# GpSimd instead of ScalarE makes the high part of each x chunk

## The chip, the cores and the metric

The kernel runs on one core of a Trainium2 chip. The metric is the device time of one execution in microseconds (us). The median of three runs of the kernel before is 881.4 us (878.78 to 881.92).

## The reference

Cross-attention of image tokens x (4 x 2048 x 640) with a context of 128 tokens (120 text tokens and 8 image-prompt tokens), 20 heads of 32 features, in float32:

```python
q = _split_heads(hidden_states @ w_q, HEADS)
k = _split_heads(text @ w_k, HEADS)
v = _split_heads(text @ w_v, HEADS)
out_text = _merge_heads(_sdpa(q, k, v))
mask_ip = _ip_mask(bbox, B, S, hidden_states.dtype)
out_ip = _merge_heads(_sdpa(q, k_ip, v_ip, mask=mask_ip))
out = (out_text + IP_SCALE * out_ip) @ w_out + b_out + residual
```

The two softmaxes (over 120 text keys, and over 8 image-prompt keys with a mask) are separate; their results are added, projected, and the input is added back.

## The kernel before

**Numbers.** TensorE multiplies tiles of type float32r. To keep float32 accuracy each operand is split into a high part (the value copied into a float32r tile) and a low part (the value minus the high part), and each product is made of three matmuls: high x low, low x high, high x high. So every x chunk, weight, query and attention tile needs a copy and a subtraction.

**Tiling.** x is stored transposed (features in partitions). There are 16 tiles of 512 tokens (TILES, index t), and 5 groups of 4 heads each (G = 5, index g). A unit is one tile and one group: 80 units (UNITS), u = 5t + g. An x chunk is 128 features x 512 tokens; a tile has 5 of them, numbered c = 5t + k.

**The main loop.** All engines run their own program over the iterations i = 0 to 82, ordered by hand; semaphores join them. In iteration i TensorE makes `project(i)` (15 matmuls of 128x512, reading the five x chunks of the tile in order), `output(i - 8)` (15 matmuls), `value(i - 3)` (probabilities times values) and `score(i)`. ScalarE makes the exponentials of unit i - 1 (`exps`, 16 of 128x120), between them `q_high(i)`, then `ip_exps`, then the high parts of the x chunks (`split_x`, line 658), in iterations 6 and 7 the high parts of the output weights (`split_wo`, 3 and 2 tiles), and last `att_high(i - 3)`. VectorE makes the row maxima of the scores of unit i - 1 (`read_scores`: top and ip_s), two block transposes (`turn`) of unit i - 2, `q_low(i)`, `finish` of the output, `reciprocals` (shares), `wo_low` in iterations 6 and 7, and `att_low(i - 3)`. GpSimd makes `scale_probs(i - 2)` (line 901, small, and line 906, twice 128x960), `ip_shift(i - 1)` (line 893) and `x_low` (line 912).

`score(i)` waits until all exponentials of unit i - 1 are done, since they read the same PSUM banks. `project` needs both parts of an x chunk from the first iteration of a tile (g = 0) on.

**When x is split.** `split_at(i)` names the chunks that are split in iteration i = 5t + g: none for g = 0, chunk 0, 1 and 2 of the next tile for g = 1, 2 and 3, and chunks 3 and 4 for g = 4. `x_raw` holds two chunks; SyncE's `load_x(c)` waits until the low part of chunk c - 2 is done, and is issued one iteration ahead of the split, behind the 8 block transfers of `move_blocks` (line 333), and ahead of `store` and `load_residual`. `x_hi` and `x_lo` are rings of 8 chunks: a place is free when the projections of its old tile have read it (`x_used` or `q_mm`). Before, ScalarE waits for the load and for the ring place, and GpSimd for the high part.

The first five chunks (tile 0) are split in a preamble by `split_first_x` and a loop on GpSimd, which the change leaves alone.

Of the kernel before, what the change touches and what calls it, by code (L numbers as in the profile page):

```python
# [10 lines left out]
ACT = mybir.ActivationFunctionType  # L11
# [9 lines left out]
G = HEADS // J  # L21
# [9 lines left out]
XRING = 8  # L31
# [5 lines left out]
def wait(engine, sem, value):  # L37

    if value > 0:
        engine.wait_ge(sem, value)  # L40
# [7 lines left out]
def attention(nc, ctx, xT, ctxT, boxes, gx, gy, ident, wq, wk, wv, wkip, wvip, wo, bo, outT):  # L48
# [4 lines left out]
    def sb(name, shape, dt=F32, where=None):  # L53
        return (where or ctx).enter_context(nc.sbuf_tensor(name, shape, dt))

    def sem(name):
        return ctx.enter_context(nc.semaphore(name))
# [5 lines left out]
    x_raw = sb("x_raw", [P, 2, W])  # L63
    x_hi = sb("x_hi", [P, XRING, W], F32R)
# [92 lines left out]
    x_loaded = [sem(f"x_loaded{i}") for i in range(2)]  # L157
# [7 lines left out]
    q_mm, x_used, score_mm, pv_mm, out_mm = sem("q_mm"), sem("x_used"), sem("score_mm"), sem("pv_mm"), sem("out_mm")  # L165
    q_hi_done, x_hi_done, att_hi_done = sem("q_hi_done"), sem("x_hi_done"), sem("att_hi_done")
# [16 lines left out]
    def raw_place(kind, k):  # L183
        return raw[:, raw_use(kind, k) % RAWS, :]
# [32 lines left out]
    def is_unit(u):  # L217
        return 0 <= u < UNITS

    def split_at(i):  # L220

        t, g = divmod(i, G)
        if t + 1 >= TILES or i < 0 or g == 0:
            return []
        return [(t + 1) * G + k for k in ({1: (0,), 2: (1,), 3: (2,), 4: (3, 4)}[g])]

    def wo_at(i):

        return {OUT - 2: (0, 1, 2), OUT - 1: (3, 4)}.get(i, ())

    with nc.Block() as block:
# [350 lines left out]
        def _(act):  # L582
# [62 lines left out]
            def split_wo(k):  # L645
                act.wait_ge(wo_loaded, 16 * G)
                nc.scalar.activation(wo_hi[:, k, :], wo_raw[:, k, :], ACT.Copy).then_inc(wo_hi_done, 1)

            def split_x(c):
                act.wait_ge(x_loaded[c % 2], 16 * ((c - G) // 2 + 1))  # L650
                if c >= XRING:

                    old = c - XRING
                    if old % G < G - 1:
                        act.wait_ge(x_used, (G - 1) * (old // G) + old % G + 1)
                    else:
                        act.wait_ge(q_mm, G * (old // G) + G)
                nc.scalar.activation(x_hi[:, c % XRING, :], x_raw[:, c % 2, :], ACT.Copy).then_inc(x_hi_done, 1)  # L658

            def q_high(u):  # L660
                act.wait_ge(q_mm, u + 1)
                wait(act, score_mm, u)
                nc.scalar.activation(q_hi[:, :], q_bank[:, :], ACT.Copy).then_inc(q_hi_done, 1)  # L663

            def exps(u, j):
                act.wait_ge(scores_read, 2 * u + j // 2 + 1)
                if j % 2 == 0:
                    wait(act, turned, 2 * (u - 2) + j // 2 + 1)
                for rt in range(RT):
                    at = rt * KEYS  # L670
                    last = nc.scalar.activation(probs[:, u % 2, j, rt, 0:TEXT], s_bank[:, j, at:at + TEXT], ACT.Exp,  # L671
                                                bias=top[:, u % 2, j, rt:rt + 1],
                                                accum_out=sums[:, 0, j * RT + rt:j * RT + rt + 1])
                last.then_inc(exp_done, 1)

            def ip_exps(u):
                act.wait_ge(ip_sub_done, u + 1)
                if u:

                    act.wait_ge(scaled, 3 * (u - 1) + 1)  # L680
                nc.scalar.activation(ip_e[:, :, :], ip_x[:, :, :], ACT.Exp).then_inc(ip_exp_done, 1)

            def att_high(u):
                t, g = divmod(u, G)
                act.wait_ge(pv_mm, u + 1)
                if u == G:

                    act.wait_ge(wo_lo_done, G)
                wait(act, out_mm, G * (t - 1))
                nc.scalar.activation(by_half(att_part(t, 0, g)), by_row_tile(pv_bank), ACT.Copy).then_inc(att_hi_done, 1)  # L690

            prepare()
            for i in range(LAST):
                s = i - SCORED
                if is_unit(s):
                    exps(s, 0)
                    exps(s, 1)
                if is_unit(i):
                    q_high(i)
                if is_unit(s):  # L700
                    exps(s, 2)
                    exps(s, 3)
                    ip_exps(s)
                for c in split_at(i):
                    split_x(c)
                for k in wo_at(i):
                    split_wo(k)
                if is_unit(i - VALUED):
                    att_high(i - VALUED)
# [178 lines left out]
        @block.gpsimd  # L888
        def _(pool):
            def ip_shift(u):  # L890
                pool.wait_ge(ip_top_done, u + 1)
                wait(pool, ip_exp_done, u)
                nc.gpsimd.tensor_tensor(ip_x[:, :, :], ip_s[:, :, :, :].rearrange("p j r n -> p (j r) n"),
                                        ip_top[:, :].unsqueeze(2).to_broadcast([P, RT * J, IP]),
                                        ALU.subtract).then_inc(ip_sub_done, 1)

            def scale_probs(u):
                slot = u % 2
                pool.wait_ge(shares_done, u + 1)
                wait(pool, turned, 2 * (u - 1))  # L900
                nc.gpsimd.tensor_tensor(probs[:, slot, :, :, TEXT:].rearrange("p j r n -> p (j r) n"), ip_e[:, :, :],  # L901
                                        shares[:, slot, 1, :].unsqueeze(2).to_broadcast([P, RT * J, IP]),
                                        ALU.mult).then_inc(scaled, 1)
                for half in range(2):
                    part = probs[:, slot, 2 * half:2 * half + 2, :, 0:TEXT].rearrange("p j r n -> p (j r) n")
                    nc.gpsimd.tensor_tensor(part, part,  # L906
                                            shares[:, slot, 0, 8 * half:8 * half + 8].unsqueeze(2).to_broadcast([P, 8, TEXT]),
                                            ALU.mult).then_inc(scaled, 1)

            def x_low(c):  # L910
                pool.wait_ge(x_hi_done, c + 1)
                nc.gpsimd.tensor_tensor(x_lo[:, c % XRING, :], x_raw[:, c % 2, :], x_hi[:, c % XRING, :].bitcast(F32),  # L912
                                        ALU.subtract).then_inc(x_lo_done, 1)

            def ctx_low(k):
                pool.wait_ge(ctx_hi_done, k + 1)
                nc.gpsimd.tensor_tensor(ctx_lo[:, k, :], raw_place("ctx", k)[:, 0:B * TEXT], ctx_hi[:, k, :].bitcast(F32),
                                        ALU.subtract).then_inc(ctx_lo_done, 1)

            for k in range(CK):  # L920
                ctx_low(k)
            for c in range(G):
                pool.wait_ge(x_hi_done, c + 1)
                nc.gpsimd.tensor_tensor(x_lo[:, c, :], raw_place("x", c)[:, 0:W], x_hi[:, c, :].bitcast(F32),
                                        ALU.subtract).then_inc(x_lo_done, 1)
            for i in range(LAST):
                if is_unit(i - TURNED):
                    scale_probs(i - TURNED)
                if is_unit(i - SCORED):
                    ip_shift(i - SCORED)  # L930
                for c in split_at(i):
                    x_low(c)


# [35 lines left out]
```

## Time and profile before

| | |
|---|---|
| median of the runs | 881.4 us (878.78 to 881.92) |
| profiled execution, device time | 878.04 us |
| its span, first to last instruction | 875.7 us |
| TensorE busy | 846.7 us, 97% |
| VectorE busy | 667.3 us, 76% |
| ScalarE busy | 619.0 us, 71% |
| GpSimd busy | 458.7 us, 52% |
| mean granted TensorE clock | 0.988 |
| DMA queue q1, share of 16 engines | 75.3% |
| chain that ended last | TensorE 86%, ScalarE 5%, VectorE 4%, DMA 3% |

Times in rows are microseconds from the start of the span, unless a column says ns. PE is TensorE's matmul, PEld its weight load, DVE is VectorE, ACT ScalarE, POOL GpSimd and SPq the DMA issue on SyncE. A matmul row can last longer than the step to the next matmul, since matmuls are pipelined; what counts is the distance of their starts. A row of a timeline that ends in "[0.69 <-DMA x_raw<-xT]" says that the engine was idle for 0.69 us ahead of the instruction, and what ended that.

### The profile page before, as it was taken

The numbers are of one execution on the slowest core, as the hardware profiler recorded it, in microseconds if no ns is written. First come the engines' busy times: TensorE is split into PE (matmuls) and PEld (weight loads), VectorE is DVE, ScalarE is ACT, GpSimd is POOL, SyncE is SP. The second block draws the span as 40 slices with busy tenths as digits, with TensorE's granted clock in tenths as the row PEclk, the third lists the DMA queues.
The fourth block names the chain that finished last, engine by engine and source line by source line (L and its number), as shares of the span: only waits on it lengthen the run. The fifth ranks groups of instructions, "written<-read, shape, count | busy, mean of one in ns | idle before, by whom it ended". The sixth has DMA issues, their size and how long they took to land.

```text
span 875.7 us, 25421 instructions
## 1 busy us (share of the span) xinstructions
PE 846.7 (97%) x9274; PEld 662.4 (76%) x9274; DVE 667.3 (76%) x1057; ACT 619.0 (71%) x2929; POOL 458.7 (52%) x412
## 2 busy tenths in 40 slices
PE   7999878999999999999999999999999999999997
PEld 6798656777777777777777777777777777777775
DVE  4575768878888888778878888887788788888862
ACT  5426767778777767776787777777767877776740
POOL 5303654655565566556555655665565556556430
PEclk9999978999999999999999999999999999999999
DMA  9793794777887788777877787777787778777675
GB/s 322 256 323 85 166 233 108 194 198 190 204 219 195 193 197 204 202 182 193 208 207 190 206 205 207 182 193 197 203 207 185 203 188 207 178 204 170 161 190 176
DMA packets 83667, 173.74 MB, mean 198 GB/s; under 512 B 17272, under 2 KB 25688, under 8 KB 83288
## 3 DMA queue, kind: packets, MB, share of 16 engines
q1 hardware_dynamic: 83544, 172.14, 75.3%
q8 instruction: 73, 1.20, 0.6%
q14 instruction: 50, 0.41, 0.2%
HBM read 62.63 MB, written 24.90 MB: 100 GB/s over the span
## 4 chain that ended last, share of the span: by engine, by line
PE 86%; ACT 5%; DVE 4%; DMA 3%; SPq 2%; issue 1%; ACTq 0%; DVEq 0%
PE s_bank L502 13%; PE q_bank L476 11%; PE q_bank L477 10%; PE q_bank L478 10%; PE o_bank L534 9%; PE o_bank L535 9%; PE o_bank L536 9%; PE pv_bank L518 9%; ACT probs L671 4%; SPq L333 2%; DMA by_key<-blocks 1%; DVE top L811 1%; DMA x_raw<-xT 1%; DVE wo_lo L800 1%; DVE wq_lo L777 1%
## 5 line engine op out<-in xcount | busy, mean ns | idle before, releaser
L671 ACT ACTIVATE probs<-s_bank,top 128x120 f32<-128x120 f32 x1280 | 445.8, 402 | 178.0 <-DVE ip_s L813 178.0
L671 ACT ACTIVATION_READ_ACCUMULATOR probs<-s_bank,top 128x1 f32 x1280 | 317.4, 248 | 0.0
L906 POOL TENSOR_TENSOR probs<-probs,shares 128x960 f32<-128x960 f32 x160 | 285.3, 1805 | 0.0
L912 POOL TENSOR_TENSOR x_lo<-x_raw,x_hi 128x512 fp32r<-128x512 f32 x75 | 95.8, 1286 | 261.4 <-ACT x_hi L658 261.4
L837 DVE STREAM_TRANSPOSE blocks<-probs 128x1024 f32<-128x1024 f32 x160 | 197.6, 1235 | 7.2 <-POOL probs L906 7.0
L811 DVE TENSOR_REDUCE top<-s_bank 128x8 f32<-128x960 f32 x160 | 184.2, 1151 | 9.8 <-PE s_bank L502 3.0
L476 PE MATMUL q_bank<-x_lo,wq_hi 128*128 128x512 f32 x400 | 169.2, 423 | 0.0
L477 PE MATMUL q_bank<-x_hi,wq_lo 128*128 128x512 f32 x400 | 160.5, 401 | 0.0
L478 PE MATMUL q_bank<-x_hi,wq_hi 128*128 128x512 f32 x400 | 160.1, 400 | 0.0
L502 PEld LDWEIGHTS s_bank<-keys,q_hi 32*128 32x128 f32 x2560 | 107.3, 188 | 40.8 <-issue 40.8
L502 PE MATMUL s_bank<-keys,q_hi 32*128 32x128 f32 x2560 | 126.5, 278 | 7.9 <-ACT probs L671 7.9
L843 DVE TENSOR_TENSOR q_lo<-q_bank,q_hi 128x512 fp32r<-128x512 f32 x80 | 55.3, 692 | 56.5 <-ACT q_hi L663 56.5
L476 PEld LDWEIGHTS q_bank<-x_lo,wq_hi 128*128 128x128 f32 x400 | 76.4, 191 | 21.0
L502 PE MATMUL s_bank<-keys,q_lo 32*128 32x128 f32 x1280 | 91.3, 272 | 0.0
L478 PEld LDWEIGHTS q_bank<-x_hi,wq_hi 128*128 128x128 f32 x400 | 76.6, 191 | 18.8
L477 PEld LDWEIGHTS q_bank<-x_hi,wq_lo 128*128 128x128 f32 x400 | 76.8, 192 | 15.2
L856 DVE SCALAR_TENSOR_TENSOR out_sb<-o_bank,bias,residual 128x512 f32<-128x512 f32 x75 | 56.1, 748 | 40.1 <-PE o_bank L536 40.1
L534 PE MATMUL o_bank<-att_even,wo_hi 128*128 128x512 f32 x200 | 78.3, 392 | 0.0
L535 PE MATMUL o_bank<-att_even,wo_lo 128*128 128x512 f32 x200 | 78.3, 391 | 0.0
L536 PE MATMUL o_bank<-att_even,wo_hi 128*128 128x512 f32 x200 | 77.8, 389 | 0.0
L901 POOL TENSOR_TENSOR probs<-ip_e,shares 128x128 f32<-128x128 f32 x80 | 33.9, 424 | 73.8 <-DVE shares L829 73.8
L535 PE MATMUL o_bank<-att_odd,wo_lo 128*128 128x512 f32 x175 | 68.5, 391 | 0.0
(118 smaller groups left out, 1255.2 us busy)
## 6 DMA issues: line engine op xcount, KB each, us to landing
by_key<-blocks SPq DMA_DIRECT2D x640, 128.0 KB, 2.5
x_raw<-xT SPq DMA_DIRECT2D x76, 256.0 KB, 3.3
residual<-xT SPq DMA_DIRECT2D x75, 256.0 KB, 3.6
outT<-out_sb SPq DMA_DIRECT2D x75, 256.0 KB, 3.4
raw<-wk SPq DMA_DIRECT2D x8, 320.0 KB, 4.8
raw<-wv SPq DMA_DIRECT2D x8, 320.0 KB, 6.4
raw<-wkip SPq DMA_DIRECT2D x8, 320.0 KB, 3.5
raw<-wvip SPq DMA_DIRECT2D x8, 320.0 KB, 8.4
```

Of the source, the lines that this page charges most:

```text
L476: nc.tensor.matmul(q_bank[:, :], wq_hi[:, k, cols], x_lo[:, c % XRING, :], start=k == 0, stop=False)
L477: nc.tensor.matmul(q_bank[:, :], wq_lo[:, k, cols], x_hi[:, c % XRING, :], start=False, stop=False)
L478: last = nc.tensor.matmul(q_bank[:, :], wq_hi[:, k, cols], x_hi[:, c % XRING, :], start=False, stop=k == G - 1)
L502: last = nc.tensor.matmul(s_bank[:, j, cols], q[feats, cols], keys[feats, part, g, :], start=n == 0, stop=n == 2)
L534: nc.tensor.matmul(bank[:, :], wo_hi[:, k, cols], att_part(t, 1, k), start=k == 0, stop=False)
L535: nc.tensor.matmul(bank[:, :], wo_lo[:, k, cols], att_part(t, 0, k), start=False, stop=False)
L536: last = nc.tensor.matmul(bank[:, :], wo_hi[:, k, cols], att_part(t, 0, k), start=False, stop=k == G - 1)
L671: last = nc.scalar.activation(probs[:, u % 2, j, rt, 0:TEXT], s_bank[:, j, at:at + TEXT], ACT.Exp, bias=top[:, u % 2, j, rt:rt + 1], accum ...
L811: nc.vector.tensor_reduce(top[:, u % 2, heads, :], bank[:, :, :, 0:TEXT], AX_X, ALU.max, negate=True)
L837: nc.vector.transpose(blocks[:, slot, :, :, at, :].rearrange("p l h i q -> p i (l h) q"), probs[:, slot, 2 * half:2 * half + 2, :, :].rear ...
L906: nc.gpsimd.tensor_tensor(part, part, shares[:, slot, 0, 8 * half:8 * half + 8].unsqueeze(2).to_broadcast([P, 8, TEXT]), ALU.mult).then_in ...
L912: nc.gpsimd.tensor_tensor(x_lo[:, c % XRING, :], x_raw[:, c % 2, :], x_hi[:, c % XRING, :].bitcast(F32), ALU.subtract).then_inc(x_lo_done, 1)
```

## The change

GpSimd makes the high part of the x chunks of tiles 1 to 15 itself and then the low part. ScalarE's function `split_x` and its calls go away; GpSimd's `x_low` becomes `split_x`, which takes over the waits for the load and for the ring place, copies, waits for its own copy by semaphore, and subtracts. The number, order and place of the chunks in GpSimd's program stay as they were.

```diff
-            def split_x(c):
-                act.wait_ge(x_loaded[c % 2], 16 * ((c - G) // 2 + 1))
-                if c >= XRING:
-
-                    old = c - XRING
-                    if old % G < G - 1:
-                        act.wait_ge(x_used, (G - 1) * (old // G) + old % G + 1)
-                    else:
-                        act.wait_ge(q_mm, G * (old // G) + G)
-                nc.scalar.activation(x_hi[:, c % XRING, :], x_raw[:, c % 2, :], ACT.Copy).then_inc(x_hi_done, 1)
-
...
-                for c in split_at(i):
-                    split_x(c)
...
-            def x_low(c):
+            def split_x(c):
+                pool.wait_ge(x_loaded[c % 2], 16 * ((c - G) // 2 + 1))
+                if c >= XRING:
+
+                    old = c - XRING
+                    if old % G < G - 1:
+                        pool.wait_ge(x_used, (G - 1) * (old // G) + old % G + 1)
+                    else:
+                        pool.wait_ge(q_mm, G * (old // G) + G)
+                nc.gpsimd.tensor_copy(x_hi[:, c % XRING, :], x_raw[:, c % 2, :]).then_inc(x_hi_done, 1)
                 pool.wait_ge(x_hi_done, c + 1)
                 nc.gpsimd.tensor_tensor(x_lo[:, c % XRING, :], x_raw[:, c % 2, :], x_hi[:, c % XRING, :].bitcast(F32),
                                         ALU.subtract).then_inc(x_lo_done, 1)
...
                 for c in split_at(i):
-                    x_low(c)
+                    split_x(c)
```

## Rows read from the trace of the kernel before

**Rows 1.** The page, part 1: busy time and share of each engine.

```profile
PE 846.7 (97%) x9274; PEld 662.4 (76%) x9274; DVE 667.3 (76%) x1057; ACT 619.0 (71%) x2929; POOL 458.7 (52%) x412
```

**Rows 2.** Busy time by stretch: length, busy of each engine, clock, DMA share, GB/s.

```profile
124.40:134.40 10.00, 8.99 (x90) 6.78 (x91) 7.59 (x10) 4.53 (x15) 6.88 (x4) 0.50 0.87 212
141.40:144.70 3.30, 3.30 (x26) 2.70 (x22) 3.12 (x4) 1.26 (x3) 3.30 (x3) 0.50 0.47 103
...
153.46:828.20 674.74, 674.39 (x7704) 522.00 (x7700) 543.24 (x841) 515.14 (x2517) 384.64 (x350) 1.00 0.77 196
```

**Rows 3.** Timeline of TensorE: start, length, instruction; first matmuls of projections.

```profile
153.46 0.51 PE L476 MATMUL q_bank<-x_lo,wq_hi 128*128 128x512 f32 x1
...
452.53 0.50 PE L476 MATMUL q_bank<-x_lo,wq_hi 128*128 128x512 f32 x1
...
455.44 0.40 PE L476 MATMUL q_bank<-x_lo,wq_hi 128*128 128x512 f32 x1
...
828.23 0.50 PE L476 MATMUL q_bank<-x_lo,wq_hi 128*128 128x512 f32 x1
```

**Rows 4.** Groups by line, ScalarE and GpSimd: busy, mean ns, idle before.

```profile
L658 ACT ACTIVATE x_hi<-x_raw 128x512 fp32r<-128x512 f32 x75 | 51.4, 727 | 1.0 <-DMA x_raw<-xT 1.0
...
L906 POOL TENSOR_TENSOR probs<-probs,shares 128x960 f32<-128x960 f32 x160 | 285.3, 1805 | 0.0
L912 POOL TENSOR_TENSOR x_lo<-x_raw,x_hi 128x512 fp32r<-128x512 f32 x75 | 95.8, 1286 | 261.4 <-ACT x_hi L658 261.4
...
L893 POOL TENSOR_TENSOR ip_x<-ip_s,ip_top 128x128 f32<-128x128 f32 x80 | 33.0, 412 | 41.1 <-DVE ip_top L819 39.7
```

**Rows 5.** The page, part 6: the x loads, KB, median us to landing.

```profile
x_raw<-xT SPq DMA_DIRECT2D x76, 256.0 KB, 3.3
```

**Rows 6.** Timeline of SyncE and GpSimd ahead of the tile at 452.53 (g = 4).

```profile
445.46 1.07 SPq L296 DMA_DIRECT2D x_raw<-xT  x2
...
446.69 0.41 POOL L893 TENSOR_TENSOR ip_x<-ip_s,ip_top 128x128 f32<-128x128 f32 x1
451.22 2.54 POOL L912 TENSOR_TENSOR x_lo<-x_raw,x_hi 128x512 fp32r<-128x512 f32 x2 [4.12 <-ACT x_hi L658]
453.71 0.42 POOL L901 TENSOR_TENSOR probs<-ip_e,shares 128x128 f32<-128x128 f32 x1
```

**Rows 7.** The same view in the next iterations (g = 0 and 1).

```profile
461.18 0.41 POOL L901 TENSOR_TENSOR probs<-ip_e,shares 128x128 f32<-128x128 f32 x1 [3.18 <-DVE shares L829]
...
465.46 0.59 SPq L296 DMA_DIRECT2D x_raw<-xT  x1
...
470.49 1.28 POOL L912 TENSOR_TENSOR x_lo<-x_raw,x_hi 128x512 fp32r<-128x512 f32 x1 [4.91 <-ACT x_hi L658]
```

**Rows 8.** Timeline in iteration 6: ScalarE, GpSimd, and TensorE's next projection.

```profile
125.31 0.36 ACT L681 ACTIVATE ip_e<-ip_x 128x128 f32<-128x128 f32 x1
126.36 0.63 ACT L658 ACTIVATE x_hi<-x_raw 128x512 fp32r<-128x512 f32 x1 [0.69 <-DMA x_raw<-xT]
...
127.06 1.27 POOL L912 TENSOR_TENSOR x_lo<-x_raw,x_hi 128x512 fp32r<-128x512 f32 x1 [6.67 <-ACT x_hi L658]
...
130.06 0.80 PE L476 MATMUL q_bank<-x_lo,wq_hi 128*128 128x512 f32 x1
```

**Rows 9.** Chain of work that ended last, iterations 6 to 8: start, length, piece.

```profile
127.64 1.80 DVE wo_lo L800 x2
...
129.89 2.41 DVE wo_lo L800
...
132.90 1.07 DVE top L811
...
144.51 1.06 DVE top L811
...
151.97 1.56 PE s_bank L502 x46
```

**Rows 10.** Groups by line, VectorE, 40 to 60 us: weight subtraction, GpSimd idle.

```profile
L755 DVE TENSOR_TENSOR w_lo<-raw,w_hi 128x640 fp32r<-128x640 f32 x2 | 1.6, 825 | 3.5 <-ACT w_hi L595 3.5
```

**Rows 11.** Line 518 from 150 to 152 us: ns min/median/max, first and last start.

```profile
L518 PE MATMUL pv_bank<-by_key,values_even x32: 376/376/400, 150.5 to 151.2; 64*32 64x256 f32 x32
```

## The prediction

> **What bounds the kernel now.** I read the page's share of busy time first: TensorE is busy 846.7 of the profiled 875.7 us, ScalarE 71%, GpSimd 52% [rows 1]. That is an average, so next I asked where the 29 us without TensorE lie, with busy time by stretch. From 153.46 to 828.20 us TensorE is busy 674.39 of 674.74 us at a granted clock of 1.00 (the 2.4 GHz level), so nothing that another engine does is waited for there [rows 2]. The starts of iteration 9 and of iteration 79 stand in the timeline at 153.46 and 828.23 [rows 3]: 70 iterations in 674.77 us, 9.64 us each. The reader should see that in these iterations ScalarE's copy can't be the limit; it is a passenger, and so is GpSimd.
>
> What is left is the head. Iterations 7 and 8 run from 130.06 [rows 8] to 153.46, 23.4 us where two steady ones take 19.3, and in parts of the head the clock is granted at 0.50, the 1.2 GHz level [rows 2]. In this stretch ScalarE stands in the chain that ended last. That is where a ScalarE instruction can be worth time, so the forecast splits in two: what is gained in iterations 6 and 7, and whether GpSimd stays in time in the 71 steady ones.
>
> **What leaves ScalarE.** 75 copies of 727 ns, 51.4 us of busy time [rows 4], 5 per row tile, in front of att_high. In the steady part this is worth nothing: TensorE has no gap for it to fill. Its cover is whole; if it were gone at most one copy per iteration would count.
>
> **What comes to GpSimd.** 75 copies of 128x512. The trace has no GpSimd copy, so I bound it. Above: the two-operand subtraction of the same tile, 1286 ns [rows 4]. Below: the smallest GpSimd operation, 128x128 in 412 ns, a quarter of the elements [rows 4]. The value c I take is 0.75 us, close to ScalarE's 727 ns for the same tile and in the middle of the two. It adds 75 x 0.75 = 56 us, so GpSimd goes from 458.7 to 515 us, 59% of the span. Between copy and subtraction GpSimd now waits for its own semaphore; I take 0.1 us, an estimate from the head, where x_hi ends at 126.36 + 0.63 = 126.99 and its reader on GpSimd starts at 127.06 [rows 8].
>
> The Trainium skill (GPSIMD Engine Reference, 4.1 Engine selection) says that one-input operations on GpSimd run at roughly one element a cycle per lane; with its 1.2 GHz that is an estimate of 0.43 us plus dispatch, and the sum below would only gain slack. The same page's section 3 says that a two-input operation is about twice as slow as on VectorE, which speaks against giving GpSimd such work. No row here shows the copy.
>
> **Is GpSimd in time in the steady part?** Its order in an iteration is scale_probs, ip_shift, split. ip_shift ends early and then GpSimd sits idle until ScalarE's copy comes. The worst iteration is the one with g = 4, which has two chunks. In the one ahead of the tile that begins at 452.53: ip_shift ends at 447.10, the two loads are issued by SyncE at 445.46 and about half a microsecond later, the subtractions run 451.22 to 453.76, scale_probs starts at 453.71 [rows 6]. A load lands 3.3 us after its issue [rows 5], so the chunks are there at 448.8 and 449.3, over 2 us ahead of the present subtraction, which waits only for ScalarE's program order. The changed GpSimd starts at 448.8 and needs 2 x (0.75 + 0.1 + 1.29) = 4.3 us: finished at 453.1, 0.7 us sooner than now. With c = 1.29 it is 2 x 2.68 = 5.4 us, 454.2, that is 0.4 us later than now.
>
> Who waits for it: the projection of the next tile, from 452.53, reads chunk 4 at 455.44 [rows 3], and chunk 3 a quarter of that way, 0.7 us, ahead of it. Chunk 4 is late only if 448.8 + 2 x (c + 1.39) exceeds 455.44, so c above 1.93 us. In iterations with g = 1 to 3 the one load is issued at 465.46 [rows 7], lands at 468.8, and copy and subtraction end at 470.9 (c = 1.29: 471.5); now the subtraction ends at 471.77 [rows 7]. So scale_probs starts no later there. It can't start much sooner either: without a split ahead of it, as at 461.18, it waited for VectorE's shares until 8.65 us after the iteration began [rows 7].
>
> What is queued behind GpSimd's new waits: the wait for the x load and for the ring place both come ahead of the next scale_probs. The ring place of chunks 3 and 4 is freed by the first two of the five steps of the same iteration's projection, 0.7 and 1.5 us into it, ahead of the load's landing. SyncE's load_x waits for the subtraction two chunks back, which ended an iteration before. So no queue is held up, and the steady part costs 0. If this cover went (a late scale_probs), transposes, the 8 block transfers and then the PV product of the unit would follow, and TensorE would wait.
>
> **The head, iteration 6.** ScalarE ends ip_exps at 125.67 and then idles 0.69 us for the x load before x_hi, which ends at 126.99 [rows 8]; only then comes wo_hi, which VectorE's wo_lo needs. Without the x copy wo_hi starts at once: 126.99 - 125.67 = 1.3 us sooner. VectorE's three wo_lo run 127.64 to 132.29, the last taking 2.41 us [rows 9], though the same 128x640 subtraction with no GpSimd work beside it takes 825 ns [rows 10]. The stretched one begins while GpSimd is in scale_probs. So there are two ends. If only the start moves, the row maxima (top) start at 132.90 - 1.3 = 131.6. If the three also get clear of scale_probs, as their start at 126.33 lets them (3 x 0.83, or 3 x 1.1 as the first two of them took, (129.89 - 127.64) / 2; they end 128.8 to 129.7, and GpSimd's new split runs from the load's landing at 126.36 to 128.5 and its small multiply of 0.42 us to 128.9), att_low of 0.6 us ends by 130.3, and the top starts when TensorE has delivered the scores, a little behind the start of the next projection at 130.06 [rows 8]: 130.4, a gain of 2.5. I take 2.2, nearer the second end, since the last wo_lo would start before GpSimd's long multiplies.
>
> The Trainium skill (SBUF — State Buffer, Who interferes with whom) says that a VectorE instruction with two SBUF inputs and a GpSimd instruction that reads SBUF block each other. By that rule the 2.41 us against 825 ns is such a block, the trace agrees, and the new GpSimd copy would itself compete with the first wo_lo.
>
> **Iteration 7.** The chain goes on through exps, scores and ip_exps, so the 2.2 us arrives at its end. Here the missing x_hi frees another 0.5 us ahead of wo_hi (3, 4), but GpSimd's scale_probs, no longer behind the subtraction, now meets wo_lo. Gain between +1.1 (both unblocked, 144.51 to 143.4 [rows 9]) and -0.7 (one blocked by a multiply of 1.8 us [rows 4]). Little of a gain gets through: in iteration 8 the last matmul of the PV product starts at 151.2 [rows 11], so the scores could start at 151.5 at the soonest, against 151.97 now [rows 9]. I count 0, with -0.7 and +0.5 as ends, and +1.1 only where the projection ahead of that PV product gets faster too. From iteration 9 all is rigid again, so what the head gives stays.
>
> **Sum.** Profiled execution 878.04 us (span 875.7) - 2.2 - 0 - 0 = 875.8 us. The median of the runs shown is 881.4, 3.4 above the profiled one, and they go from 878.78 to 881.92. Beside the median: 881.4 - 2.2 = **879.2 us**, 0.25% less.
>
> **Rivals.**
> - *The head gives nothing or little* (no gain: 881.4). The granted clock may move with the changed gaps: a stretch at 0.50 costs half of the matmul time in it, so one like 141.40 to 144.70 [rows 2] under a projection is worth up to 1.7 us, and most of the 2.2 us is gone if one more comes. Against it: starting earlier closes TensorE's gaps rather than widening them. For it: the clock falls and rises several times in the head.
> - *The head gives more*: 2.5 + 1.1 from the two upper ends, and up to about 1 us from the projection at 142.24, which now runs at 0.50 until 144.7 [rows 2]; together up to 4.6, 876.8. It needs three things at once.
> - *The copy is slow* (the other side). One mechanism: chunk 4 of each tile late for the g = 0 projection. It decides from c = 1.93 us. At c = 2.5 us it costs 2 x 0.57 = 1.1 us in each of 15 tiles, 17 us: 898. For it: subtraction into fp32r tiles takes 1286 ns where the slope between 128 and 960 elements, (1805 - 412) / 832 = 1.67 ns, gives 1.05 us, so the type costs something on GpSimd. Against it: 1.93 is 1.5 times the two-operand price.
> - *The change does not do what it says*: ScalarE loses 51 us but stays idle in front of exps either way, and GpSimd starts no sooner since another wait comes first, say the load. Then 881.4, as in the first.
>
> **How the numbers follow.** Forecast, gain 1 to 3.3 us, 878.1 to 880.4: 0.57. Little or no gain, 880.4 to 882.5: 0.22. More gain, 876 to 878.1: 0.12. Slow copy or a late transfer, above 883: 0.09. What a measurement of this kernel can tell from no change is about 0.5%, 4.4 us here. The median itself moves by 3 us between executions, so the range reaches down to 875.0 (the forecast from the lowest run, 878.78, less 3.6) and up to 882.2, and the slow copy is left out. Faster by over 0.5% (below 877.0): most of the third case only if all ends meet, 0.14. Slower by over 0.5%: the slow copy, 0.09. The rest 0.77.
>
> **What would show it.** Iterations 9 to 79 again 9.64 us each with TensorE busy throughout; a GpSimd COPY of 128x512 near 0.75 us, and below 1.93 in any case; GpSimd's second x_lo of g = 4 ended 0.6 us into the next tile, now 453.76 - 452.53 = 1.2; wo_hi straight behind ip_e in iteration 6 and its third wo_lo near 0.8 to 1.1 us; iteration 9 starting near 151.3 instead of 153.46. It is wrong if TensorE waits for x_lo at a tile's start, if the steady period is longer, or if the stretches at 0.50 lie elsewhere and eat the 2.2 us.

## The result and the profile after

The changed kernel takes 878.05 us (median of 20 runs) against 879.25 us for the kernel before (20 runs). The ratio is 0.9979, with a 95% interval of 0.997 to 0.9989: 0.2% less, 1.8 us (1.0 to 2.6); the two medians alone lie 1.2 us apart. The forecast was 0.25%, 2.2 us. It is clear of zero and well inside the 0.5% that I had called the limit for one comparison; more runs made it visible.

The profiled execution itself shows no gain. It took 879.26 us, span 877.1, where the one of before took 878.04. The page's first part, as in [rows 1]:

```profile
PE 847.6 (97%) x9274; PEld 664.0 (76%) x9274; DVE 665.2 (76%) x1057; ACT 580.2 (66%) x2854; POOL 507.0 (58%) x487
```

ScalarE lost 39 us of busy time, GpSimd won 48. The 75 rows of ScalarE's copy sum to 51.4 us [rows 4], but their ends overlap the next instruction's start, so a copy was worth 39 / 75 = 0.52 us. TensorE's 847.6 us is as before. The groups by line, as in [rows 4], show the new copy. Columns: busy us, mean ns | idle before, and what ended it.

```profile
L908 POOL TENSOR_TENSOR x_lo<-x_raw,x_hi 128x512 fp32r<-128x512 f32 x75 | 96.4, 1285 | 6.0
L906 POOL CAST x_hi<-x_raw 128x512 fp32r<-128x512 f32 x75 | 45.9, 612 | 146.4 <-DMA x_raw<-xT 146.4
```

It is called CAST, takes 612 ns, and what GpSimd waits for ahead of it is now the load; in [rows 4] it was ScalarE.

**The steady part.** TensorE's timeline at the first matmuls of iterations 9 and 79, as in [rows 3], and the stretch between them, as in [rows 2]:

```profile
155.02 0.50 PE L476 MATMUL q_bank<-x_lo,wq_hi 128*128 128x512 f32 x1
...
830.03 0.50 PE L476 MATMUL q_bank<-x_lo,wq_hi 128*128 128x512 f32 x1
```

```profile
155.02:830.03 675.01, 674.43 (x7704) 522.02 (x7701) 543.07 (x841) 480.55 (x2450) 427.04 (x415) 1.00 0.77 196
```

675.01 us for 70 iterations, 9.64 us each, TensorE busy for 674.43. Nothing is gained or lost here. The iteration ahead of the tile that begins at 454.33 (g = 4, two chunks), the timeline of SyncE and GpSimd as in [rows 6]:

```profile
447.64 1.05 SPq L296 DMA_DIRECT2D x_raw<-xT  x2
...
447.70 0.41 POOL L880 TENSOR_TENSOR ip_x<-ip_s,ip_top 128x128 f32<-128x128 f32 x1
450.74 0.62 POOL L906 CAST x_hi<-x_raw 128x512 fp32r<-128x512 f32 x1 [2.62 <-DMA x_raw<-xT]
451.43 1.28 POOL L908 TENSOR_TENSOR x_lo<-x_raw,x_hi 128x512 fp32r<-128x512 f32 x1
452.66 0.61 POOL L906 CAST x_hi<-x_raw 128x512 fp32r<-128x512 f32 x1
453.35 1.28 POOL L908 TENSOR_TENSOR x_lo<-x_raw,x_hi 128x512 fp32r<-128x512 f32 x1
454.58 0.41 POOL L888 TENSOR_TENSOR probs<-ip_e,shares 128x128 f32<-128x128 f32 x1
```

The copy starts when the load lands, 6.04 us into the iteration (444.70, 9.63 us before 454.33). The second low part ends 0.3 us into the next tile, where it was 1.2 before. From copy to subtraction is 0.07 us beyond the copy's end.

**The head.** In iteration 6 the chain from ip_e over the output weights to the next top; ScalarE, GpSimd and VectorE in the timeline, as in [rows 8] and [rows 9]:

```profile
128.10 0.36 ACT L670 ACTIVATE ip_e<-ip_x 128x128 f32<-128x128 f32 x1
128.30 2.03 ACT L647 ACTIVATE wo_hi<-wo_raw 128x640 fp32r<-128x640 f32 x3
...
126.51 0.61 POOL L906 CAST x_hi<-x_raw 128x512 fp32r<-128x512 f32 x1 [3.32 <-DMA x_raw<-xT]
127.20 1.26 POOL L908 TENSOR_TENSOR x_lo<-x_raw,x_hi 128x512 fp32r<-128x512 f32 x1
129.24 0.96 POOL L888 TENSOR_TENSOR probs<-ip_e,shares 128x128 f32<-128x128 f32 x1 [0.78 <-DVE shares L816]
130.17 4.70 POOL L893 TENSOR_TENSOR probs<-probs,shares 128x960 f32<-128x960 f32 x2
...
129.12 4.10 DVE L787 TENSOR_TENSOR wo_lo<-wo_raw,wo_hi 128x640 fp32r<-128x640 f32 x3
133.74 1.14 DVE L798 TENSOR_REDUCE top<-s_bank 128x8 f32<-128x960 f32 x1
```

wo_hi follows ip_e at once. From the start of ip_e to the start of top it is now 5.6 us. The kernel before has its tops at these times in the same view:

```profile
132.82 1.14 DVE L811 TENSOR_REDUCE top<-s_bank 128x8 f32<-128x960 f32 x1
...
144.43 1.14 DVE L811 TENSOR_REDUCE top<-s_bank 128x8 f32<-128x960 f32 x1
```

That makes 132.82 - 125.31 = 7.5 us before (7.6 by the chain's row, which counts from 132.90 [rows 8, 9]). In iteration 7 the same distance is 140.91 to 144.27, 3.4 us, against 4.4 (ip_e at 140.00). So 1.9 and 1.1 us were gained in the chain. Yet iterations 0 to 8 took 57.58 to 155.02, 97.4 us, and before 56.23 to 153.46, 97.2. The stretches with the granted clock at 0.50 (columns as in [rows 2]) lie elsewhere:

```profile
107.00:112.80 5.80, 5.80 (x49) 4.91 (x49) 4.19 (x8) 2.31 (x14) 5.62 (x6) 0.50 0.81 176
120.00:123.00 3.00, 3.00 (x8) 2.30 (x7) 2.97 (x6) 1.99 (x12) 3.00 (x3) 0.50 0.64 146
130.20:133.20 3.00, 3.00 (x8) 2.32 (x8) 3.00 (x3) 0.62 (x2) 3.00 (x3) 0.50 0.95 210
140.40:146.80 6.40, 5.54 (x55) 4.87 (x56) 5.38 (x10) 3.88 (x16) 4.70 (x3) 0.50 0.64 138
```

In this execution a slow piece covers the scores of iteration 7, from 141.26 on, and most of the projection behind them, where before only the scores' second half and part of the projection lay in one [rows 2]. And the chain of iteration 6 started late: iteration 4, at a mean clock of 0.86, took 10.42 us and not 9.17. Iterations 4 and 5 before and after, columns as in [rows 2]:

```profile
97.29:106.46 9.17, 6.35 (x100) 4.69 (x96) 6.42 (x11) 7.72 (x37) 4.97 (x5) 1.00 0.72 177
106.46:116.77 10.31, 7.89 (x99) 5.86 (x96) 7.64 (x12) 6.96 (x36) 6.56 (x8) 0.83 0.86 242
...
98.63:109.05 10.42, 7.62 (x100) 5.91 (x96) 6.96 (x12) 6.75 (x35) 7.36 (x9) 0.86 0.75 180
109.05:119.58 10.53, 8.04 (x100) 6.02 (x96) 6.95 (x11) 6.87 (x35) 4.31 (x5) 0.82 0.81 231
```

In sum the clock stood at 0.50 for the same 20.5 us of iterations 0 to 8 in both profiles. (The one of after has a further slow piece from 41.25 to 44.66, ahead of iteration 0, which begins 1.35 us later.) So here a chain that is 3.0 us shorter bought no time at an equal share of slow clock. One profile pair can't show a gain of 1.8 us under this.

### The profile page after: what moved, and what is told of

It reads as the page before. It is cut to its first block, busy times and chain, and to the rows that moved or that the text cites. A ratio compares the mean times of both kernels' runs of the same rounds, so it can differ in the third digit from the quotient of the medians.

```text
span 877.1 us, 25421 instructions
## 1 busy us (share of the span) xinstructions
PE 847.6 (97%) x9274; PEld 664.0 (76%) x9274; DVE 665.2 (76%) x1057; ACT 580.2 (66%) x2854; POOL 507.0 (58%) x487
## 4 chain that ended last, share of the span: by engine, by line
PE 88%; ACT 5%; DVE 3%; DMA 2%; SPq 1%; issue 1%; DVEq 0%; ACTq 0%
PE s_bank L502 13%; PE q_bank L476 12%; PE q_bank L477 10%; PE q_bank L478 10%; PE o_bank L534 9%; PE o_bank L535 9%; PE o_bank L536 9%; PE pv_bank L518 9%; ACT probs L660 4%; SPq L333 1%; DMA by_key<-blocks 1%; DVE top L798 1%; DVE wq_lo L764 1%; DMA raw<-wkip 1%; PE s_bank L393 1%
## 5 line engine op out<-in xcount | busy, mean ns | idle before, releaser
L906 POOL CAST x_hi<-x_raw 128x512 fp32r<-128x512 f32 x75 | 45.9, 612 | 146.4 <-DMA x_raw<-xT 146.4
L908 POOL TENSOR_TENSOR x_lo<-x_raw,x_hi 128x512 fp32r<-128x512 f32 x75 | 96.4, 1285 | 6.0
```

## The experiments

All ratios are to the kernel before on the same chip. The distances "ip_e to top" are from the start of one to the start of the next in iterations 6 and 7, read as above.

### Where is the gain: head or steady part

**The changed kernel again.**

> The changed kernel once more, beside the others of this set. Head theory (the gain is made in iterations 6 and 7, where ScalarE's x copy stood ahead of the copies of the output weights): ratio 0.998, the time from the start of ip_e to the start of the next top again 5.6 us in iteration 6 and 3.4 us in iteration 7 (kernel before: 7.6 and 4.5). Clock theory (the difference is made by where the slow stretches of TensorE's clock fall): the same distances, but the time of iterations 0 to 8 differs by more than 1 us from that of the first profile, 97.4 us.

877.79 us, ratio 0.9971 (0.995 to 0.9992); distances 5.64 and 3.36 us. Iterations 0 to 8 took 97.0 us in its profile, only 0.5 us from the first. The gain repeats in a second set of runs and the distances are the same to the hundredth. That the length of the head would differ by over 1 us was not seen; but this profile too has 20.5 us at 0.50 in iterations 0 to 8, so it didn't put the clock theory to the test.

The granted clocks of all runs do. Of the 35 runs of the kernel before in this set 14 have a mean clock under 0.986; of the 12 here none, and none of the 20 runs of the first comparison. The mean span is 1.8 us shorter (877.8 to 876.1), and the mean clock rose from 0.9863 to 0.9878, which I estimate at up to 1.4 us of the 1.8 (the same share of the span, if matmuls fill the slow stretches). Runs at the same clock differ less than the 1.8: spans of 878.2 before and 877.1 after at 0.986 (6 runs each), 875.7 and 876.5 at 0.988 (11 and 1), 875.4 and 874.8 at 0.990 (4 and 5). So about 0.4 us (by the estimate) to 1.1 is there at an equal clock, and the rest is that the changed kernel spends less time at 0.50.

**Weights first on ScalarE.** The kernel before with two steps swapped:

```diff
+                for k in wo_at(i):
+                    split_wo(k)
                 for c in split_at(i):
                     split_x(c)
-                for k in wo_at(i):
-                    split_wo(k)
```

> The kernel before with one swap: in iterations 6 and 7 ScalarE makes the output weights' high parts first and the x chunk's after them; all x copies stay on ScalarE. Head theory: as good as the change, ratio 0.998, ip_e to top 5.6 us or a little less in iteration 6 and 3.4 to 4.0 us in iteration 7. Steady theory (the gain is the 51 us that ScalarE no longer spends on x in all tiles): ratio 1.000, only the change itself gains.

876.56 us, ratio 0.9954 (0.9934 to 0.9975). No copy has moved to another engine, and it is at least as fast as the change, faster than the 0.998 expected; 1 of its 12 runs has a clock under 0.986. Distances 3.88 and about 3.3 us. Its timeline in iteration 6, GpSimd and VectorE:

```profile
128.89 1.62 POOL L912 TENSOR_TENSOR x_lo<-x_raw,x_hi 128x512 fp32r<-128x512 f32 x1 [7.99 <-ACT x_hi L658]
130.47 0.41 POOL L901 TENSOR_TENSOR probs<-ip_e,shares 128x128 f32<-128x128 f32 x1
...
127.08 2.29 DVE L800 TENSOR_TENSOR wo_lo<-wo_raw,wo_hi 128x640 fp32r<-128x640 f32 x3
129.94 1.15 DVE L811 TENSOR_REDUCE top<-s_bank 128x8 f32<-128x960 f32 x1
```

The three wo_lo take 2.29 us and not 4.10, since GpSimd, held back by the late x_hi, does nothing until they are nearly done. In the changed kernel GpSimd is free early and its scale_probs runs into them. That is the 1.8 us between the distances 3.88 and 5.64.

**Two chunks alone on GpSimd, and all but these two.** Chunks 10 and 11 are those of iterations 6 and 7. The first kernel is the kernel before plus

```diff
+ON_POOL = (10, 11)
...
             def x_low(c):
+                if c in ON_POOL:
+                    pool.wait_ge(x_hi_done, c)
+                    pool.wait_ge(x_loaded[c % 2], 16 * ((c - G) // 2 + 1))
...
+                    nc.gpsimd.tensor_copy(x_hi[:, c % XRING, :], x_raw[:, c % 2, :]).then_inc(x_hi_done, 1)
```

and a wait that keeps ScalarE's 73 copies in order with these two; the second is the changed kernel with these two chunks copied by ScalarE ahead of the weights, as before.

> The kernel before, but GpSimd copies chunks 10 and 11 (those of iterations 6 and 7) and ScalarE the other 73. Head theory: the whole gain of the change, ratio 0.998, and ip_e to top 5.6 and 3.4 us. Steady theory: ratio 1.000.

877.42 us, ratio 0.9976 (0.9945 to 1.0007); distances 5.33 and 3.36 us. Its runs scatter most, 873.8 to 886.4 us. Its profile shows one way how: behind a wait of 1.93 us for a block transfer at 332.76 the clock is at 0.50 from 334.14 to 340.97, and iterations 9 to 78 take 679.5 us and not 675. So the steady part isn't the same in every execution.

> The changed kernel, but ScalarE copies chunks 10 and 11 as before; GpSimd copies the other 73. Head theory: nothing gained, ratio 1.000, ip_e to top 7.6 and 4.5 us. Steady theory: ratio 0.998. Both: the period of the steady iterations stays 9.64 us.

880.31 us, ratio 0.9988 (0.9969 to 1.0006); distances 6.73 and 4.44 us; iterations 9 to 78 take 674.8 us, 9.64 each. Its ScalarE and VectorE in iteration 6:

```profile
127.30 0.35 ACT L678 ACTIVATE ip_e<-ip_x 128x128 f32<-128x128 f32 x1
127.50 0.68 ACT L655 ACTIVATE x_hi<-x_raw 128x512 fp32r<-128x512 f32 x1
128.02 2.03 ACT L648 ACTIVATE wo_hi<-wo_raw 128x640 fp32r<-128x640 f32 x3
...
128.83 4.67 DVE L798 TENSOR_TENSOR wo_lo<-wo_raw,wo_hi 128x640 fp32r<-128x640 f32 x3 [0.47 <-ACT wo_hi L648]
```

Both intervals just reach 1.000 and they overlap, so the times alone don't settle it. The distances do: two copies of 75 carry the shortening, 73 carry none. (Iteration 6 expected 7.6 and has 6.73, since here the chunk had landed before ScalarE came to it; the 0.69 us of waiting in [rows 8] is missing.) The clocks go with them: under 0.986 in 6 of the 12 runs where the old order stands, in 1 of 12 where two chunks moved. Together with the swap and with the equal length of iterations 9 to 78, the steady theory is ruled out. Why a shorter chain brings fewer slow stretches no run here shows.

### How much slack GpSimd has

Each copy made 2, 3 or 4 times in a row, in the changed kernel (N is the number of copies):

```diff
+                for n in range(N - 1):
+                    nc.gpsimd.tensor_copy(x_hi[:, c % XRING, :], x_raw[:, c % 2, :]).then_inc(cast_done, 1)
+                    pool.wait_ge(cast_done, (N - 1) * (c - G) + n + 1)
                 nc.gpsimd.tensor_copy(x_hi[:, c % XRING, :], x_raw[:, c % 2, :]).then_inc(x_hi_done, 1)
```

> The changed kernel with each GpSimd copy made twice, 1.4 us in place of 0.69. Slack theory: a pair of chunks ends at 6.1 + 2 x (1.38 + 1.29) = 11.4 us, 1.1 us ahead of the need: the time of the changed kernel, ratio to the kernel before 0.998, though GpSimd works 52 us more. If GpSimd's time counts anywhere in the steady part: above 1.000.

> The changed kernel with each GpSimd copy made three times in a row, one behind the other by semaphore: 3 x 0.69 = 2.1 us in place of 0.69. The forecast's limit was c = 1.93 us with chunks landing 5.9 us into the iteration. Slack theory: at the edge; a chunk pair ends at 6.1 + 2 x (2.07 + 1.29) = 12.8 us against 12.5 needed, so 0 to 0.6 us late per tile: 0 to 9 us, 878 to 887. If the slack is smaller (the transposes or block transfers bind first): over 9 us.

> The same with four copies in a row, 2.76 us. Slack theory: chunk 4 is late by 6.1 + 2 x (2.76 + 1.29) - 12.5 = 1.7 us in each of 15 tiles, 25 us, and up to 45 us if the late scale_probs also delays the block transfers: 903 to 923. If GpSimd's work were hidden whatever it takes (busy about 75% of the span): 878.

| copies | c with its waits, us | median, us | ratio |
|---|---|---|---|
| 1 | 0.69 | 877.79 | 0.9971 (0.995 to 0.9992) |
| 2 | 1.38 | 877.76 | 0.9975 (0.9957 to 0.9994) |
| 3 | 2.07 | 880.98 | 1.0024 (1.0005 to 1.0042) |
| 4 | 2.76 | 902.93 | 1.0252 (1.0216 to 1.0289) |

A second copy costs nothing. A third costs about 4 us by the ratios (3 by the medians, from different chips), a fourth 20 to 22 more. Iterations 9 to 78 take 675.0, 675.4, 677.2 and 699.2 us in the four profiles. With the 0.1 us that the forecast counted for the wait its limit is 2.03 us: costs begin near it, and with four copies it gives 2 x 0.73 = 1.5 us in each of 15 tiles, 22 us. Both times stand as expected, the one with four at the lower end of its 903 to 923. Who waits with four, the waits of TensorE from 160 to 790 us (in this kernel line 477 reads x_lo):

```profile
PE q_bank L477 <- POOL x_lo L912: 14.0, 12, 2.1
PE pv_bank L519 <- DMA by_key<-blocks: 2.8, 2, 2.0
```

With three the first is 0.9 us in 2 waits. The first projection of a tile waits for the low part, up to 2.1 us, and the block transfers come second, as said.

### The clock in the head

15 matmuls without use in each of iterations 4 to 7, where `output` does not run yet:

```diff
+            def fill(i):
+                pe.wait_ge(v_rest_read, B)
+                for k in range(G):
+                    for n in range(3):
+                        nc.tensor.matmul(o_bank[:, :], wq_hi[:, k, 0:P], wq_lo[:, k, 0:W],
+                                         start=n == 0, stop=n == 2)
...
+                if B <= i < OUT:
+                    fill(i)
```

> The kernel before, with 15 further matmuls of 128x512 on TensorE in each of iterations 4 to 7, into the output bank, which is free there; their result is not used. They stand where output(i - 8) stands from iteration 8 on. Clock theory of the head's spread (the slow stretches come from TensorE's gaps in iterations 4 to 7): the granted clock stays at 1.00 from 95 to 155 us, iterations 4 to 8 take 50 to 53 us in place of 56, ratio 0.994 to 0.997, and the runs lie closer together. If the clock is not the cause, the added work costs 0 to 2 us: ratio 1.000 to 1.002.

879.91 us, ratio 0.9996 (0.9974 to 1.0017). A miss for the clock theory as I had put it: iterations 4 to 8 take 56.1 us and not 50 to 53, and the runs lie no closer together (876.15 to 883.15). The clock itself did rise, from a mean of 0.985 to 0.994, which would be 7 us of the span, yet the time stayed: the filling costs about what it gives back. The clock holds only up to iteration 6. In iteration 7 TensorE still stands and waits for the exponentials behind the weights' split, and there the clock falls:

```profile
137.00:147.00 10.00, 6.69 (x59) 5.83 (x60) 7.91 (x12) 6.92 (x30) 6.04 (x4) 0.66 0.58 132
```

> The changed kernel with the same 60 filling matmuls. With the clock held, what the change gives shows by itself: 2 to 3 us less than the other filled kernel (1.9 us in iteration 6 and 1.1 us in iteration 7 by the distance from ip_e to top, less what TensorE then hides). If the gain of the change is made by the clock, the two filled kernels are alike within 0.5 us.

874.88 us, ratio 0.9944 (0.9927 to 0.9961), 5.0 us less than the other filled kernel. With the filling the change is worth more than without it, and more than the 2 to 3 us expected of the chain. The mean clock differs too, 0.9938 and 0.9958, an estimated 1.9 us of the 4.5 between the mean spans; the 2.6 left are what was expected. Its own profile isn't a typical execution (877.93 us, the slowest of its 12): iteration 6 took 14.3 us there, GpSimd waiting up to 7.5 us for its x load. Which slow piece the shorter chain avoids in the others, I can't say from it.

> The filling matmuls on the kernel before with the two swapped steps on ScalarE (weights first, then the x chunk). Head theory: like the filled changed kernel, ratio 0.994; if GpSimd's copy is worth something for itself once the clock is held: at least 1.5 us slower than that one.

871.76 us (6 runs), ratio 0.9913 (0.9889 to 0.9937), the lowest of all: 0.9% less than before. I had expected the filled changed kernel's 0.994; the intervals just overlap. Its profile, from 97 us on:

```profile
97.00:107.00 10.00, 10.00 (x123) 7.75 (x116) 7.14 (x12) 7.79 (x37) 5.79 (x7) 1.00 0.74 179
107.00:117.00 10.00, 10.00 (x112) 7.76 (x112) 7.67 (x13) 6.87 (x35) 6.83 (x7) 1.00 0.80 221
117.00:127.00 10.00, 8.49 (x89) 6.39 (x91) 8.11 (x13) 8.76 (x39) 2.74 (x3) 1.00 1.07 232
127.00:137.00 10.00, 10.00 (x134) 7.83 (x130) 7.69 (x13) 8.04 (x39) 5.51 (x5) 1.00 0.81 187
137.00:147.00 10.00, 9.37 (x110) 7.14 (x103) 8.58 (x14) 8.05 (x38) 5.96 (x6) 1.00 0.52 121
```

The clock is at 1.00 throughout and iterations 0 to 8 take 91.5 us (56.13 to 147.64), 5.7 less than in the profile of before. So the clock is worth some microseconds in the head. The filling paid where the chain was short too, and not on the kernel before.

### The weights' split out of the chain

The changed kernel, with ScalarE copying three weight tiles in iteration 5 and two in iteration 6 behind att_high, and VectorE subtracting them one at a time where it waits anyway:

```diff
-        return {OUT - 2: (0, 1, 2), OUT - 1: (3, 4)}.get(i, ())
+        return {OUT - 3: (0, 1, 2), OUT - 2: (3, 4)}.get(i, ())
...
+                for k in {OUT - 2: (0,), OUT - 1: (2,)}.get(i, ()):
+                    wo_low(k)
                 if is_unit(i):
                     q_low(i)
                 if is_unit(r):
                     turn(r, 1)
+                for k in {OUT - 2: (1,), OUT - 1: (3,)}.get(i, ()):
+                    wo_low(k)
```

> The changed kernel with the split of the output weights taken out of the head's chain: ScalarE copies three tiles at the end of iteration 5 and two at the end of iteration 6, behind att_high, where it otherwise waits for VectorE; VectorE subtracts one tile ahead of q_low and one behind the second transpose in iterations 6 and 7, where it otherwise waits, and the fifth in the old place. Head theory (what ends late in iterations 6 and 7 is the weights' split between ip_e and top): ip_e to top falls from 5.6 to about 2.5 us in iteration 6 and stays near 3 us in iteration 7; 2 to 4 us less than the changed kernel, ratio to the kernel before 0.994 to 0.996. If the late block transfers of unit 3 bind in iteration 6 instead: no gain, 0.998.

875.21 us (7 runs), ratio 0.9944 (0.9921 to 0.9967); distances 2.92 and 2.25 us. 2.6 us less than the changed kernel, as the head theory says; but the two were measured on different chips, and the intervals of their ratios overlap. On its own chip the kernel with the doubled copy, 877.76 us, stands 2.6 us above it too, again with intervals that overlap. Each wo_lo takes 0.76 to 0.79 us now. VectorE in iteration 6:

```profile
127.74 0.78 DVE L787 TENSOR_TENSOR wo_lo<-wo_raw,wo_hi 128x640 fp32r<-128x640 f32 x1
131.39 1.16 DVE L798 TENSOR_REDUCE top<-s_bank 128x8 f32<-128x960 f32 x1 [1.26 <-PE s_bank L502]
```

The second row shows that VectorE now waits for the scores and no longer for the weights' split. But the weights hold up something else: behind att_high of iteration 5 ScalarE now waits for their load, ahead of the next exponentials.

```profile
120.72 1.99 ACT L647 ACTIVATE wo_hi<-wo_raw 128x640 fp32r<-128x640 f32 x3 [2.67 <-DMA wo_raw<-wo]
```

Iteration 6 takes 12.28 us in this profile, against 10.32 in that of the changed kernel.

> The same with the 60 filling matmuls in iterations 4 to 7. Head and clock theories together: the best of all, ratio 0.990 to 0.993, 872 to 875 us, and the runs closer together. If the filling only helps by chance: as the kernel without it.

875.12 us, ratio 0.994 (0.9919 to 0.9961): no better than without the filling, and not the 0.990 to 0.993 expected. In its profile ScalarE comes to the weights sooner and waits 5.58 us for their load:

```profile
121.02 1.99 ACT L656 ACTIVATE wo_hi<-wo_raw 128x640 fp32r<-128x640 f32 x3 [5.58 <-DMA wo_raw<-wo]
```

Iteration 6 takes 15.7 us, and from 126.57 to 136.81 the clock is at 0.50. In the swapped kernel with the filling the weights are split an iteration later, without a wait. That is the likely reason why the filling helps that one and not this one; no run takes the wait away.

## Why the prediction was right, point by point

**The steady part costs 0: right.** Period 9.64 us before and after, and doubling the copy changes nothing. The order of events in an iteration was as drawn: the load's landing starts the copy, and the split ends before the shares for scale_probs or the next tile need it.

**The copy's price: 0.75 us forecast, 0.61 measured**, plus 0.07 us for the wait and not 0.1. It was taken near ScalarE's 727 ns. The sum is not touched. By what the Trainium skill states (GPSIMD Engine Reference, 4.1 Engine selection), that one-input operations run at roughly line rate, 512 elements would be an estimated 0.43 us plus dispatch; the measured 612 ns lies between that estimate and mine.

**The limit of the slow-copy rival, c = 1.93 us: right as far as the steps show.** With the wait counted it is 2.03: no cost at 1.38, 3 to 4 us at 2.07, 25 at 2.76. The chunk times vary between tiles (the copy of chunk 3 starts 5.0 to 6.7 us into the iteration), so the knee is soft.

**The head, first term: 2.2 us forecast in iteration 6, 1.9 measured** (7.5 to 5.6). The end at 1.3 us, wo_hi starting sooner, was there. The second part, that the three wo_lo get clear of scale_probs, failed: they took 4.10 us and not 2.5 to 3.4, the third alone 2.41 as before. I had tied scale_probs to a split that starts at the load's landing and ends well behind VectorE's start. In the measured execution the load had landed 1.6 us ahead of ip_e, GpSimd was through at 128.46, and scale_probs went off at 129.24 as soon as the shares were there, beside the first wo_lo. The run with the swap shows what the forecast had pictured: 2.29 us for the three with GpSimd held back.

**The head, second term: 0 forecast in iteration 7, 1.1 us measured in the chain.** The two wo_lo took 1.77 us, not blocked by a multiply. In the profiled execution it did not come through, since iteration 4 had run longer at 0.50 and a slow piece lay on what follows. The forecast's "iteration 9 starting near 151.3" was wrong for this one: 155.02.

**The sum: 2.2 us forecast, 1.8 (1.0 to 2.6) measured; the size is in part luck.** The chain got 3.0 us shorter (1.9 + 1.1). The forecast let 2.2 us of that arrive at iteration 9 and stay, and had the clock only as something that could take it back ("gives nothing or little"). The runs show it otherwise. At an equal clock only about 0.4 to 1.1 us arrived; the rest came because the changed kernel spends less time at 0.50, a gain by the clock that the sum did not have. In the one profiled execution nothing arrived. The time of 879.2 us says nothing either: it was built on a median of three runs, 881.4, and the kernel before has 879.25 over 20. What the forecast had right is the place (the head, by ScalarE's step ahead of the weights), the sign, and that the steady part is indifferent. That most of the gain comes from two of 75 copies is shown by the distances and the clocks, not by the times alone.

## What to carry to other kernels

When the bounding engine has no gaps in the steady part, relieving another engine of 39 us of busy time is worth nothing there; look for the one place outside it where the moved step stands in front of something late. If that is what gains, the cheapest form is to reorder the steps and move nothing: the swap of two steps on ScalarE gave 0.5%, the move 0.2 to 0.3% (their intervals overlap). An engine that is set free early may start work that collides with the chain it was to help. And where the granted clock differs between executions, compare runs at the same clock before putting a gain down to a shorter chain.

## What was not expected of the hardware

- The same three 128x640 subtractions with two SBUF inputs on VectorE took 2.29 us beside a GpSimd that is idle nearly to their end and 4.10 or 4.65 us beside one that multiplies in SBUF; GpSimd's small multiply beside them took 0.96 us in place of 0.41, and its two long ones 4.70 in place of 3.54. The Trainium skill (SBUF — State Buffer, Who interferes with whom) says that a VectorE instruction with two SBUF inputs contends with a GpSimd instruction that reads SBUF; the trace agrees here.
- GpSimd's one-input copy of 128x512 from float32 to float32r took 612 ns, less than half of its two-input subtraction (1285 ns). ScalarE's copy has rows of 0.63 to 0.73 us, but the next instruction can start 0.52 us after its start (127.50 and 128.02 above), so GpSimd isn't the faster one on this tile.
- How long the clock is at 0.50 in the head decides more than the change: iterations 0 to 8 took 91.5 us with the clock at 1.00 throughout (swapped kernel with the filling), 95.5 us with 17.1 us at 0.50 (swapped kernel), 97.2 and 97.4 with 20.5 us (before, after), and 99.4 with 23.9 us (all but two copies moved).
